# Stacking the split keys and queries of a first layer group by group, inside SBUF

## The edit

The three parts are copied straight from KS and QS into KX and QX, from SBUF to SBUF, one transfer for each group, part and operand: 96 a batch, each on 16 partitions, in order of groups. Each group has a semaphore of its own, and the first score piece of a group waits for it. The DRAM scratch KD and QD goes. ON, which had shared memory with KS, gets memory of its own.

```diff
-        KD = nc.dram_tensor("KD", (3, P, N0), BF16).ap()
-        QD = nc.dram_tensor("QD", (3, P, HQ), BF16).ap()
...
-        ON = KS[:].rearrange("p a n -> p (a n)")[:, 0:G0 * Q].bitcast(F32).rearrange("p (g q) -> p g q", q=Q)
+        ON = sb("ON", [P, G0 // 2, Q], F32, mA)
...
-        k_parked = sem("k_parked")
-        k_stacked = sem("k_stacked")
-        q_parked = sem("q_parked")
-        q_stacked = sem("q_stacked")
+        stacked = [sem(f"stacked_{g}") for g in range(G0)]
...
-            def park_q(b, first):
-
-                if not first:
-                    sp.wait_ge(q_stacked, after(b, 16 * 6, 0))
-                    apart(sp)
+            def stack(b):
+
                 sp.wait_ge(lo_done, after(b, 6, 6))
-                sp.dma_start(QD.rearrange("a p n -> p a n"), QS[:]).then_inc(q_parked, 16)
-
-            def stack(b, first):
-
-                if not first:
-                    sp.wait_ge(k_stacked, after(b, 16 * 6, 0))
-                    apart(sp)
-                sp.wait_ge(lo_done, after(b, 6, 4))
-                sp.dma_start(KD.rearrange("a p n -> p a n"), KS[:, :, 0:N0]).then_inc(k_parked, 16)
-                sp.wait_ge(k_parked, after(b, 16, 16))
-                if not first:
-
-                    park_q(b, first)
-                for r, part in enumerate(PART_K):
-                    sp.dma_start(KX[D0 * r:D0 * r + D0, :, :], KD[part].rearrange("(g d) n -> d g n", g=G0)
-                                 ).then_inc(k_stacked, 16)
-                if first:
-                    park_q(b, first)
-                sp.wait_ge(q_parked, after(b, 16, 16))
-                for r, part in enumerate(PART_Q):
-                    sp.dma_start(QX[D0 * r:D0 * r + D0, :, :], QD[part].rearrange("(g d) n -> d g n", g=G0)
-                                 ).then_inc(q_stacked, 16)
-
-            stack(0, True)
+                for g in range(G0):
+                    for r, part in enumerate(PART_K):
+                        sp.dma_start(KX[D0 * r:D0 * r + D0, g, :], KS[D0 * g:D0 * g + D0, part, 0:N0]
+                                     ).then_inc(stacked[g], 16)
+                    for r, part in enumerate(PART_Q):
+                        sp.dma_start(QX[D0 * r:D0 * r + D0, g, :], QS[D0 * g:D0 * g + D0, part, :]
+                                     ).then_inc(stacked[g], 16)
+
+            stack(0)
...
             with sp.Fori(0, B - 1) as b:
                 max_rows(b)
-                stack(b + 1, False)
+                stack(b + 1)
             max_rows(B - 1)
...
                         if m == 0:
                             te.wait_ge(consts, 25)
-                            te.wait_ge(k_stacked, after(nb, 16 * 6, 16 * 6))
-                            te.wait_ge(q_stacked, after(nb, 16 * 6, 16 * 6))
                             te.wait_ge(v_copied, after(nb, 4, 2))
...
                 s, w = CH0[c]
+                if i == 0:
+                    te.wait_ge(stacked[g], after(b, 16 * 12, 16 * 12))
```

## The computation

```python
query = q @ w_q.T; key = k @ w_k.T; value = v @ w_v.T
query = query.reshape(b, n, N_HEAD, D_HEAD).transpose(0, 2, 1, 3)
query = query.reshape(b, N_KV_GROUPS, H_PER_G, n, D_HEAD)
key = key.reshape(b, s, N_KV_GROUPS, D_HEAD).transpose(0, 2, 1, 3)
scores = jnp.einsum('bghnd,bgsd->bghns', query, key) / D_HEAD ** 0.5
scores = jnp.where(mask, scores, jnp.finfo(scores.dtype).min)
attention = jax.nn.softmax(scores, axis=-1)
...
x = x + jnp.tanh(g_xattn[0]) * _L0_xattn_ref(_layernorm(x, axis=-1), ctx_4096, ctx_4096, ...)
x = x + jnp.tanh(g_ffn[0]) * _L0_ffn_ref(_layernorm(x, axis=-1), ...)
```

## Baseline

| | before |
|---|---|
| median of the runs | 2897.01 us |
| span of the profiled execution | 2894.7 us |
| TensorE busy | 2699.0 us, 93% |
| VectorE busy | 1310.9 us, 45% |
| ScalarE busy | 866.8 us, 30% |
| bytes moved by DMA | 82.03 MB, mean 28 GB/s |
| first score piece, last score piece | 67.2 us, 1236.9 us |
| TensorE busy in 340 to 380 us (a change of batch), granted clock | 14.39 us, 0.72 |
| TensorE busy in 440 to 600 us (inside a batch), granted clock | 158.22 us, 1.00 |

### One profiled run, no edit

How to read it: one execution, slowest core, us unless ns; L and a number is a source line. 1 busy time by engine, 2 the same in 40 slices (tenths; PEclk the granted TensorE clock), 3 DMA queues, 4 the chain that set the end, 5 groups by cost and what they waited for, 6 DMA issues and landing times.

```text
span 2894.7 us, 36701 instructions
## 1 busy us (share of the span) xinstructions
PE 2699.0 (93%) x12520; PEld 1391.3 (48%) x12520; DVE 1310.9 (45%) x3319; ACT 866.8 (30%) x1060; POOL 36.6 (1%) x56
## 2 busy tenths in 40 slices
PE   5899869996999789988999999999999999999998
PEld 3333523343333433334555555555556555555564
DVE  2787247842776258831533323334144332243432
ACT  1355315541455225531222222222212222222222
POOL 2000000000000000000000000000000000000000
PEclk8899979997999989999999999999999999999999
DMA  9300330005100420003000000001010010100000
GB/s 196 101 2 2 59 72 2 2 1 84 48 2 2 74 56 1 2 1 95 1 12 18 40 19 12 1 12 57 0 30 1 11 57 1 30 0 12 9 3 8
DMA packets 32693, 82.03 MB, mean 28 GB/s; under 512 B 6223, under 2 KB 11343, under 8 KB 32496
## 3 DMA queue, kind: packets, MB, share of 16 engines
q1 hardware_dynamic: 25472, 43.93, 8.0%
q0 software_dynamic: 7024, 35.54, 3.8%
HBM read 69.04 MB, written 10.16 MB: 27 GB/s over the span
## 4 chain that ended last, share of the span: by engine, by line
PE 86%; DMA 5%; DVE 4%; issue 2%; ACT 1%; SPq 0%; DVEq 0%; ACTq 0%
PE PS L870 14%; PE PS L681 8%; PE PS L652 7%; PE PS L817 7%; PE PS L668 6%; PE PS L669 6%; PE PS L798 5%; PE PS L844 4%; PE PS L830 4%; PE PS L857 4%; PE PS L858 4%; PE PS L859 4%; PE PS L823 4%; DMA QX<-QD 4%; PE PS L584 2%
## 5 line engine op out<-in xcount | busy, mean ns | idle before, releaser
L1151 DVE CUSTOM_DVE_ANT_0 RS<-PS,mq 128x400 bf16<-128x400 f32 (+1 forms) x1024 | 582.2, 575 | 276.6 <-PE PS L652 254.1
L970 ACT ACTIVATE PT<-PS 128x1024 f32<-128x1024 f32 (+1 forms) x416 | 425.6, 1023 | 402.6 <-PE PS L669 402.6
L870 PE MATMUL PS<-PT,V 128*97 128x512 f32 (+1 forms) x960 | 467.4, 592 | 0.0
L652 PE MATMUL PS<-KX,QX 96*128 96x400 bf16 (+1 forms) x1024 | 354.7, 349 | 114.8 <-DMA QX<-QD 97.2
L1060 ACT ACTIVATE PT<-PS 128x1024 f32<-128x1024 f32 (+1 forms) x240 | 245.5, 1023 | 657.6 <-PE PS L859 656.2
L1266 DVE TENSOR_REDUCE pm<-PS 128x1 f32<-128x466 f32 x512 | 325.3, 642 | 167.0 <-PE PS L830 166.0
L668 PE MATMUL PS<-QX,KX 98*128 98x512 bf16 (+1 forms) x832 | 319.8, 384 | 7.6 <-DMA QX<-NMT 7.6
L669 PE MATMUL PS<-mT,identb 128*128 128x512 bf16 (+1 forms) x832 | 318.2, 382 | 0.0
L652 PEld LDWEIGHTS PS<-KX,QX 96*128 96x128 bf16 x1024 | 99.8, 98 | 429.7 <-DVE pm L1151 268.5
L830 PE MATMUL PS<-K1H,Q1H 96*128 96x466 f32 x512 | 275.8, 550 | 10.1 <-DVE Q1L L1262 10.1
L681 PE MATMUL PS<-PT,VX 128*32 128x256 f32 (+1 forms) x3328 | 266.1, 391 | 2.2 <-ACT PT L970 2.2
(11 more groups left out here) (134 smaller groups left out, 2163.0 us busy)
## 6 DMA issues: line engine op xcount, KB each, us to landing
C<-in_ctxT POOLq DMA_DIRECT2D x7, 3202.0 KB, 11.1
Wo<-in_wo POOLq DMA_DIRECT2D x16, 768.0 KB, 6.2
KX<-KD SPq DMA_DIRECT2D x24, 400.2 KB, 14.9
QX<-QD SPq DMA_DIRECT2D x24, 256.0 KB, 26.2
KD<-KS SPq DMA_DIRECT2D x4, 1200.8 KB, 4.5
QD<-QS SPq DMA_DIRECT2D x4, 768.0 KB, 5.1
Wq<-in_wq SPq DMA_DIRECT2D x1, 3072.0 KB, 20.1
C<-in_ctxT SPq DMA_DIRECT2D x3, 800.0 KB, 8.6
```

What stands on the lines that cost most here:

```text
L652: te.matmul(PS[:, n % 2, 0:w], QX[0:R0, g, row * P:(row + 1) * P], KX[0:R0, g, s:s + w], start=True, stop=True).then_inc(s_ready, 1)
L870: mm = te.matmul(PS[0:D1 + 1, 6 + h, :], V1[0:w, t, g, :], PT[0:w, n % 2, h * BANK:(h + 1) * BANK], start=(t == 0), stop=(t == T1 - 1))
L970: ae.activation(PT[0:w, n % 2, :], PS[0:w, 2 + 2 * (n % 2):4 + 2 * (n % 2), :].rearrange("p a n -> p (a n)"), ACT.Exp, scale=D0 ** -0.5).t ...
L1151: ve.tensor_tensor_reduce(junk[:, n % 2, 0:w], PS[:, n % 2, 0:w], mq[:, row % QT, s:s + w], 1.0, MASKED, ALU.add, ALU.max, pm[:, row, c:c ...
```

## Expected

The prediction took SyncE's 96 issues a batch, ahead of the maxima, as the new limit. Three later changes of batch save 73 us, the first batch loses 23, so 50 us saved: 2847 us, 2812 to 2908 eight times in ten.

## Measured

The kernel needs nearly the same time, 0.34% more.

The kernel became slightly slower: 2907.66 us (median of five runs, 2903.67 to 2912.92) against 2897.01 us (now five runs, 2893.97 to 2904.63); the ratio is 1.0034, with a 95% interval of 1.0018 to 1.005. The profiled execution is the longest of the five, 2912.92 us, with a span of 2910.9 us.

The account below looks back on a forecast made before the run.

Parts of the forecast that it names:

- TensorE's wait for the round trip of the stacked Q through DRAM goes: First layer, four changes of batch: TensorE's 97.2 us wait, about 24 us each, until stacked Q returned from DRAM, disappears.
- The issues on SyncE become the new limit: SyncE's queue: 96 issues a batch where there were 26, all ahead of the transfers carrying the maxima, set the limit.
- An issue takes 0.5 us, so SyncE is free 48 us after it begins: Stacking on SyncE: 96 issues take 48 us; in later batches SyncE is free at about 388, maxima land near 391.
- 24 us saved in each later change of batch: Three later changes of batch: maxima land near 391 instead of 415.45 us, saving 24 us each, 73 us together.
- 23 us lost in the first batch: First batch: loads and maxima follow the 96 issues, so transposed scores start at 116 instead of 93.4 us, 23 later.
- The 24: First batch: 17 loads of weights and rows of x, between stacking and maxima, take up to 24 us.
- 73 less 23, so 50 us faster: Whole kernel: 73 us saved in three later changes of batch, less 23 lost in the first, 50 us saved.
- The stated way to the other side: At 0.68 us an issue, stacking takes 65 us; later batches save 8 each, first loses 38: 14 us slower, 2911 us.

## Afterwards

### Why the prediction was wrong

The forecast was 2847 us, 50 us faster; the kernel took 2907.66, 10.65 us slower. The main cause of the outcome is SyncE's queue. The direct transfers that stack the split keys and queries are 96 issues a batch, each takes SyncE 0.63 us (a transfer cut in half costs the same), and the row maxima of the new batch, and in the first batch 16 loads as well, stand behind all of them. TensorE's wait for the stacked Q went from 97.2 to 4.7 us, and its wait for the maxima from 7.6 to 119.0. With only the place of the maxima in SyncE's queue changed (after 60 of the 96 issues) that wait fell to 12.6 us and the kernel took 2845.9 us; with the loads also moved ahead of the stacking it took 2801.5 us, 3.3% less than before the change.

Point by point:

- *TensorE's wait for the round trip of the stacked Q through DRAM goes.* Right, as the 4.7 us show.
- *The issues on SyncE become the new limit.* Right. With every transfer cut in two, at the same bytes, the kernel took 3157.2 us, 249.5 more, which is nearly four times 96 issues.
- *An issue takes 0.5 us, so SyncE is free 48 us after it begins.* This is the step that failed. It was put between a DRAM issue (0.43 us) and the one SBUF-to-SBUF issue that the trace before held (0.635 us). It measured 0.59 us, 0.63 from one to the next, and the whole stacking 61.1 us in the first batch and 62.9 in a later one. The row of the like kind, SBUF to SBUF, was in the trace and priced it nearly right; its transfers are of 2 KB, and no row justified taking larger ones as cheaper to issue. Why an issue from SBUF to SBUF costs more than one from DRAM is open.
- *24 us saved in each later change of batch.* Measured: 8 to 9 us each. The 15 us between are the longer stacking (62.9 us where 48 were put).
- *23 us lost in the first batch.* Measured: 32.0 us. The stacking accounts for 13 more than was forecast. The loads behind it were put at 24 us and the maxima at 3; the loads took 16.5 (102.94 to 119.45) and the maxima 6.1. The 24 was an upper bound and no reading of the loads: in the trace before SyncE issued them from 54.8 to 81.1 us and then stood 9.6 us waiting for the maxima. So 4 us of the error cancelled by luck.
- *73 less 23, so 50 us faster.* With the measured sizes it is 25.4 saved and 32.0 lost up to the last transposed score, 6.6 us slower in the profiled executions; the remaining 4 us of the 10.65 between the medians are not traced to a cause. The stated way to the other side (0.68 us an issue, 8 us saved each, 38 lost, 14 us slower; by its own terms, 41.4 + 65 + 24 + 3 less 93.4, the loss would be 40) is almost what happened, and it should have been the likeliest case. That the time still lies just inside the stated range, 2812 to 2908 us, is owed to this other way and not to the sum.

One thing was foreseen in neither: the first batch had two waits behind the same issues. VectorE may not begin its first batch until the loads have landed, so with the maxima alone sent early (after 60 of the 96 issues) the transposed scores began at 81.7 us instead of 125.6 and the batch still ended at the same time (337.44 against 337.46). With the loads alone put ahead of the stacking (2890.54 us) it ended 19.1 us sooner, with both 43.8.

The Trainium skill, on the page "DMA: Bandwidth & Descriptors", in the section "Issuing engines are not separate DMA queues", says that issuing DMAs from several engines "will only save the time on the sequencer it takes to initiate the DMA, which is usually small relative to the DMA itself". Here it is not small: 0.63 us an issue beside 2.0 to 2.2 us from issue to landing, and 61 us in a row on the critical path. The Trainium skill's page "Perfetto Trace Analysis", in the section "What "DMA-bound" means", tells apart a kernel bound on the DMA engines and one bound on the issuing sequencer, whose track is then solid; the trace agrees, with SyncE issuing for 62.9 us on end in a later change of batch while its queue holds the DMA engines 31.7% busy (in 380 to 430 us).

The work behind the last transposed score (the end of layer 0's last batch and layer 1), which the change does not touch, differed by 9.6 us between the two profiled executions; what makes batches of layer 1 take 389.2 or 392.8 us is open.

### What to carry to other kernels

When one transfer is replaced by many, price the issues as a queue: number times the time of one of the same kind (SBUF to SBUF here 0.63 us, DRAM to SBUF 0.47 us), and then look at what stands behind them on that engine, not only at the data they carry. A short transfer that the critical path needs belongs between the issues at the place where its data is ready; here that change of order turned a loss of 0.3% into a gain of 1.9%, and 3.3% with the first loads ahead. Where the trace holds one row of the very kind that will be multiplied, use that row as it is.

### What the runs showed of the hardware

The price of an issue did not follow its size: 50 KB transfers from SBUF to SBUF and halves of them both took 589 ns in the median, and the issue of the 256 KB transfers from DRAM took 431 ns in the trace before. It is not always so short: the issue of one 1,024 KB load (LB) held SyncE 6.41 us before and 4.29 us after, for a reason that no run shows.

The granted clock was low where TensorE had stood idle. In a later change of batch (windows, after the change: us, busy us of PE, PEld, DVE, ACT and POOL with instructions, PEclk, DMA share, GB/s):

```profile
340.00:380.00 40.00, 40.00 (x194) 29.39 (x193) 15.82 (x28) 10.35 (x24) 0.00 (x0) 1.00 0.07 13
380.00:410.00 30.00, 29.03 (x110) 13.57 (x109) 19.25 (x63) 0.77 (x4) 0.00 (x0) 1.00 0.33 65
410.00:440.00 30.00, 4.82 (x31) 3.29 (x30) 2.05 (x9) 2.32 (x6) 0.00 (x0) 0.62 0.28 56
```

Before, the idle time came ahead of the feed-forward part's end and the score pieces, and the clock was 0.72 in 340 to 380 us and 0.80 in 380 to 410. Now that work runs at 1.00, the upper level (2.4 GHz), and the 0.62 falls into the wait for the maxima. The whole stretch of this change of batch (305.46 to 415.50 us before, 337.46 to 438.24 after):

| | before | after |
|---|---|---|
| first K product to first transposed scores | 110.04 us | 100.78 us |
| TensorE busy, matmuls | 80.72 us, 333 | 74.63 us, 331 |
| mean granted clock | 0.84 | 0.90 |

TensorE's work is nearly the same (333 and 331 matmuls) and took 6.1 us less at the higher mean clock. That is not what shortened this change of batch: TensorE had done its part and waited 24.5 us for the maxima, so SyncE's queue set the end, and faster work on TensorE only made its wait longer.
